# A two-layer transformer kernel: layer 2's gathers, combines, bias additions, sums and stores reordered

## The edit

Tiles 0 and 1 of batch 1 are combined around the norm of batch 0 and no longer in `LAYER2`; GpSimd issues four gathers of batch 1, not six, ahead of the first power; the four bias steps of batch 0 stand after `hi` 1 and `hi` 2; `sum` stands ahead of `y` 7; and each batch is stored in two halves, with `y_out` counted twice per batch.

```diff
-LAYER2 = ([("wt", 1)] + [("cmb", t) for t in range(NT)] + [("stats", 0), ("wt", 2), ("wt", 3)]
+LAYER2 = ([("wt", 1)] + [("cmb", t) for t in range(2, NT)] + [("stats", 0), ("wt", 2), ("wt", 3)]
...
-          + [("hi", 1), ("h", 2), ("lo", 1), ("y", 0), ("q", 1), ("hi", 2), ("cmn", 2), ("wt", 4), ("vk", 0), ("h", 3), ("lo", 2)]
+          + [("hi", 1), ("bias", 0), ("bias", 1), ("h", 2), ("lo", 1), ("y", 0), ("q", 1), ("hi", 2), ("bias", 2), ("bias", 3), ("cmn", 2), ("wt", 4), ("vk", 0), ("h", 3), ("lo", 2)]
           + [("y", 1), ("tx", 0), ("hi", 3), ("o1", 0), ("o1", 1), ("h", 4), ("tl", 0), ("lo", 3), ("y", 2)]
-          + [("o1", 2), ("o1", 3), ("bias", 0), ("hi", 4), ("bias", 1), ("h", 5), ("lo", 4), ("tx", 1), ("y", 3)]
-          + [("ot", 0), ("ot", 1), ("hi", 5), ("bias", 2), ("h", 6), ("tl", 1), ("lo", 5), ("y", 4)]
-          + [("bias", 3), ("hi", 6), ("h", 7), ("lo", 6), ("pr", 0), ("y", 5), ("hi", 7), ("pr", 1), ("lo", 7)]
-          + [("y", 6), ("pr", 2), ("pr", 3), ("y", 7), ("sum", 0), ("fin", 0)])
+          + [("o1", 2), ("o1", 3), ("hi", 4), ("h", 5), ("lo", 4), ("tx", 1), ("y", 3)]
+          + [("ot", 0), ("ot", 1), ("hi", 5), ("h", 6), ("tl", 1), ("lo", 5), ("y", 4)]
+          + [("hi", 6), ("h", 7), ("lo", 6), ("pr", 0), ("y", 5), ("hi", 7), ("pr", 1), ("lo", 7)]
+          + [("y", 6), ("pr", 2), ("pr", 3), ("sum", 0), ("y", 7), ("fin", 0)])
...
-                  24: [("st", 3), ("stats", 0)], 25: [("norm", 0)],
+                  24: [("st", 3), ("stats", 0)], 25: [("cm1", 0), ("norm", 0), ("cm1", 1)],
...
             for b in range(B):
-                sp.wait_ge(y_out, b + 2)
-                sp.dma_start(out[b].rearrange("(t p) d -> p t d", p=P), yout[:, :, :]).then_inc(stored, 16)
-            sp.wait_ge(stored, 16 * B)
+                for half in range(2):
+                    sp.wait_ge(y_out, 2 * b + half + 2)
+                    tiles = slice(half * NT // 2, (half + 1) * NT // 2)
+                    sp.dma_start(out[b].rearrange("(t p) d -> p t d", p=P)[:, tiles, :], yout[:, tiles, :])\
+                        .then_inc(stored, 16)
+            sp.wait_ge(stored, 32 * B)
...
-            for i in range(6):
+            for i in range(4):
                 pool_gather(pool, 1, i)
             pool_rstd(B + 1, 0)
-            for i in range(6, TOP * NT):
+            for i in range(4, TOP * NT):
                 pool_gather(pool, 1, i)
...
+                elif name == "cm1":
+                    dve_combine(dve, 1, k, link)
...
-                                dve.wait_ge(stored, 16 * b)
+                                dve.wait_ge(stored, 32 * b)
...
-                        ins.then_inc(y_out, 1)
+                            if t % 2 == 1:
+                                ins.then_inc(y_out, 1)
...
-                            pe.wait_ge(y_out, b + 1)
+                            pe.wait_ge(y_out, 2 * b + 1)
```

## The program it belongs to

```python
x = L0_attn_x                                  # 4 batches, 512 tokens, 256 features
xn = _layernorm(x)
x = x + _L0_attn_ref(xn, ...) + _L0_ffn_ref(xn, ...)      # layer 1, with the experts
xn = _layernorm(x)                                        # layer 2
x = x + _L1_attn_ref(xn, ...) + _L1_ffn_ref(xn, ...)
# _L1_attn_ref: q, k = relu(...); vk = v_pad @ k; out = vk @ q, divided by its last row;
#               out @ w_proj.T + b_proj
# _L1_ffn_ref:  h = square(relu(x @ w1.T)); rms_norm(h) @ w2.T, w1 and w2 ternary, 1024 hidden
```

## Baseline

| what | value |
|---|---|
| time, median of 3 runs | 798.35 us (795.14 to 799.65) |
| profiled execution: time, span | 801.3 us, 799.6 us |
| busy: TensorE matmul, VectorE, ScalarE, GpSimd | 731.5, 558.8, 380.5, 345.9 us |
| chain that ended last: TensorE, VectorE, ScalarE, issue, GpSimd | 65, 18, 6, 5, 5% |
| stretch 643 to 660 us: TensorE, VectorE, GpSimd busy | 11.93, 13.84, 12.47 of 17 us |
| stretch 661 to 666 us: TensorE busy, granted clock | 5.00 of 5 us, 0.69 |
| stretch 666 to 676 us: TensorE, VectorE, GpSimd busy | 9.98, 9.14, 7.80 of 10 us |
| store of one batch, 512 KB, issue to landing (median) | 2.9 us |

### Profiler output for the unedited kernel

One profiled execution on the slowest core, in us unless ns is written; L12 is line 12 of the kernel. 1 busy time (PEld: TensorE's weight loads), 2 busy tenths in 40 slices (PEclk: granted clock), 3 DMA queues, 4 the chain that ended last, 5 costly groups with the idle time before them and its releaser, 6 DMA issues.

```text
span 799.6 us, 13892 instructions
## 1 busy us (share of the span) xinstructions
PE 731.5 (91%) x5093; PEld 575.5 (72%) x5093; DVE 558.8 (70%) x1173; ACT 380.5 (48%) x732; POOL 345.9 (43%) x337
## 2 busy tenths in 40 slices
PE   3789998999998999999899998989999979999996
PEld 2578772688875288877348876735899958888885
DVE  7776985366698457579745788947675678786755
ACT  4245127544424734422574351186366665464453
POOL 5353144352323525323352546844033577644433
PEclk9999998999999899999899999999999999999998
DMA  5912001000200100100010041210467641100000
GB/s 194 306 49 77 1 3 37 22 1 4 72 1 3 58 2 0 45 32 1 3 58 1 1 159 67 86 49 1 128 221 240 199 125 34 53 1 27 1 27 28
DMA packets 32195, 48.35 MB, mean 60 GB/s; under 512 B 3648, under 2 KB 26752, under 8 KB 31872
## 3 DMA queue, kind: packets, MB, share of 16 engines
q1 hardware_dynamic: 28048, 38.18, 14.6%
q0 software_dynamic: 3072, 8.39, 3.3%
q10 hardware_dynamic: 1008, 0.88, 0.4%
HBM read 27.32 MB, written 19.92 MB: 59 GB/s over the span
## 4 chain that ended last, share of the span: by engine, by line
PE 65%; DVE 18%; ACT 6%; issue 5%; POOL 5%; DMA 1%; POOLq 0%; SPq 0%; DVEq 0%; ACTq 0%
PE PS L549 39%; PE PS L1967 5%; PE PS L1932 4%; PE PS L2098 3%; PE PS L1953 3%; ACT union L1467 2%; PE PS L2075 2%; PE PS L1930 2%; POOL union L1111 2%; DVE acc L654 2%; PE PS L1917 2%; DVE mx L1734 1%; DVE turned L1696 1%; DVE xn L1148 1%; DVE hid_t L640 1%
## 5 line engine op out<-in xcount | busy, mean ns | idle before, releaser
L645 POOL TENSOR_TENSOR hid_l<-hid_t,hid_h 128x512 fp32r<-128x512 f32 x64 | 88.9, 1390 | 210.6 <-ACT hid_h L635 210.5
L549 PE MATMUL PS<-xTh,Wh 128*128 128x512 f32 x256 | 112.4, 439 | 2.4 <-ACT hid_t L629 1.7
L1734 DVE TENSOR_REDUCE mx<-PS 128x1 f32<-128x384 f32 (+3 forms) x176 | 102.7, 635 | 12.9 <-PE PS L1932 12.3
L635 ACT ACTIVATE hid_h<-hid_t 128x512 fp32r<-128x512 f32 x64 | 40.4, 631 | 141.6 <-DVE hid_t L640 141.6
L549 PE MATMUL PS<-xTh,Wl 128*128 128x512 f32 x256 | 103.2, 403 | 0.0
L549 PE MATMUL PS<-xTl,Wh 128*128 128x512 f32 x256 | 102.7, 401 | 0.0
L640 DVE TENSOR_TENSOR hid_t<-hid_t,PS 128x512 f32<-128x512 f32 x64 | 43.8, 685 | 62.4 <-PE PS L549 61.9
L629 ACT ACTIVATE hid_t<-PS 128x512 f32<-128x512 f32 x64 | 37.9, 592 | 92.2 <-PE PS L549 92.2
L549 PE MATMUL PS<-Wh,hid_h 128*128 128x256 f32 x256 | 77.6, 303 | 2.4 <-POOL hid_l L645 2.4
L1467 ACT ACTIVATE union<-PS 128x512 f32<-128x512 f32 (+1 forms) x144 | 67.8, 570 | 17.1 <-PE PS L1953 16.7
L549 PE MATMUL PS<-Wl,hid_h 128*128 128x256 f32 x256 | 72.5, 283 | 0.0
(11 more groups left out here) (318 smaller groups left out, 1963.0 us busy)
## 6 DMA issues: line engine op xcount, KB each, us to landing
wraw<-w_ffn_dram SPq DMA_DIRECT2D x8, 768.0 KB, 4.9
wraw<-x_sort SPq DMA_DIRECT2D x24, 256.0 KB, 3.1
y_sort<-oTs SPq DMA_DIRECT2D x24, 256.0 KB, 2.8
x_sort<-oTs SPq DMA_DIRECT2D x1, 4096.0 KB, 15.6
unit_raw<-w_moe_dram SPq DMA_DIRECT2D x1, 3072.0 KB, 11.5
acc<-x_dram SPq DMA_DIRECT2D x4, 512.0 KB, 7.4
x_sort<-oTs SPq DMA_DIRECT2D x1, 2048.0 KB, 21.4
out_dram<-yout SPq DMA_DIRECT2D x4, 512.0 KB, 2.9
```

The source lines that it names most:

```text
L549: ins = eng.matmul(psum, lhs, rhs, start=first and n == 0, stop=last and n == 3 * len(pairs) - 1)
L635: eng.activation(hid_h[n % 2][m][:, :], hid_t[h % 2][:, :], ACT.Copy).then_inc(XS["hi_done"], 1)
L645: eng.tensor_tensor(hid_l[n % 2][m][:, :], hid_t[h % 2][:, :], hid_h[n % 2][m][:, :].bitcast(F32), ALU.subtract).then_inc(XS["lo_done"], 1)
L1734: emptied(dve.tensor_reduce(mx[:, t, h:h + len(heads)], bank[:, 0:len(heads) * w].rearrange("p (j q) -> p j q", q=w), AX.X, ALU.max), RING ...
```

## On the chip

Run time stayed within half a per cent, down by 0.48%.

The kernel after takes 792.26 us, the median of nine runs (791.09 to 795.25), against 796.83 us for nine runs of the kernel before (795.14 to 800.66). The ratio is 0.9952, with a 95% interval of 0.9929 to 0.9974: 3.8 us less, and between 2.1 and 5.7 us by the interval; the two medians by themselves lie 4.6 us apart.

A forecast was written before the change was run, and what follows sets the result against it. TensorE bounds the kernel, so only its gaps count: 2.0 us up to the first product, 0.5 for the clock, 1.0 for the bias and 0.3 for the store, about 3.8 us in sum, give 794.5 us, range 791.5 to 797.7.

The forecast's parts named there:

- The power no longer waits for gathers: First gap, layer 2: with two gathers fewer the power waits only for the variance; the norm starts 0.9 us earlier.
- Half of the combine queue goes: Second gap, behind the first transposes: half of eight combine operations go; 2.0 us up to the first product, 0.9 included.
- The lower clock behind that gap: The 5 us after the second gap, granted clock 0.69: a shorter gap may save part of that, counted 0.5 us.
- The bias moves off a low half: Third gap, where TensorE waited 1.81 us: the bias additions move to where GpSimd is idle, 1.0 us.
- The other side: Moved bias stretches four VectorE operations about 1.07 us each, early gain lost: near 802.5 us; slower by over 0.5% 0.08.
- Sums ahead of the last product: Sums placed ahead of the last product should be neutral, because the final step waits for both.
- The last store in halves: Last store goes out in halves: 0.3 us, an estimate from the 2.9 us to landing.

## Afterwards

### Why the prediction was right in its sum and wrong in some of its terms

The prediction said 794.5 us, 3.85 us less than its starting time, from shorter waits of TensorE in the first 45 us of layer 2. Measured were 3.8 us by the ratio (0.9952, 0.9929 to 0.9974) and, in profiled executions, 4.58 us in the stretch from the variance of batch 0 to the first product of batch 1 (47.18 to 42.60 us). The time itself, 792.26 us, is 2.24 us under 794.5; 1.52 of that is the starting time, 798.35 us from three runs, where nine give 796.83. By the ratio the gain is 0.48%: within 0.5%, to which the prediction gave a chance of 0.44, at the edge of faster by over 0.5%, to which it gave 0.48.

The main cause is that two tiles of batch 1 are combined around the first norm and no longer behind the transposes. With that alone the stretch fell to 43.46 us, 3.72 of the 4.58, TensorE's waits in it fell by 2.14 us (2.18 with the whole change), and the time ratio was 0.9945 (0.9921 to 0.9968). With two gathers fewer ahead of the first power as well it was 43.10 us, which is no clear difference: the same code differed by up to 0.65 us in a stage. Since the intervals of all the partial kernels overlap, the shares rest on one profiled execution each. Below, the first product is TensorE's first with the second weight matrix.

- **The power no longer waits for gathers, 0.9 us.** It was 0.95 us: the transposes start 3.61 us after the variance instead of 4.56. With two gathers fewer and nothing else changed it was 1.78 us, since there no combine stands in front of the norm. That kernel shows how little the step is worth by itself: its waits over the whole stretch fell by 0.17 us only.
- **Half of the combine queue goes, 2.0 us to the first product with the part above.** It was 2.55 us: the gap ahead of that product fell from 2.21 to 0.54 us. The waits for late gathers were only 0.22 and 0.28 us.
- **The lower clock behind that gap, 0.5 us.** This term was mis-sized. The stage from the first product to the attention products ran at a granted clock of 0.79 before and at 1.00 after; TensorE's busy time in it fell from 8.18 to 6.75 us, 1.43 us. The clock had also fallen in the last stage of batch 0 (0.77), which the prediction did not count; there it is 1.00 as well, and that stage is 0.90 us shorter.
- **The bias moves off a low half, 1.0 us.** The wait fell from 1.81 to 0.74 us, 1.07, but the stage that it closes, from the attention products on, became only 0.61 us shorter (12.66 to 12.05): a wait of 0.32 us is new in it. With the bias moved and nothing else, this stage and the last one of batch 0 were 1.58 us shorter together.
- **The other side: bias additions stretch VectorE's operations in its busiest stretch, four times 1.07 us.** The stretching came true, but less of it and in another place. Two of the four additions fell ahead of the attention products: beside them and the sums of squares two combine operations took 1.82 us instead of 0.99 and a small weight operation 0.61 instead of 0.19, and TensorE waited 0.91 us there, which the sum had left out. The other two (663.25 to 665.20 us) met a product that reads PSUM, 0.69 us as ever, and a low half of 0.84 us instead of 0.68; and the early gain was not lost. The wait isn't the bias's alone either: with everything changed but the bias it was 1.29 us and with only the two gathers fewer 1.28, from GpSimd's sums of squares; with everything changed but the gathers it was 0.76, and with the combines alone there was none.
- **Sums ahead of the last product, neutral.** In the kernel after, yes: TensorE doesn't wait there. But the reason given, that the last step waits for both, was incomplete. With everything changed but the bias TensorE waited 1.32 us in front of the sums, since GpSimd was late, and the last stage of batch 0 took 7.56 us, against 6.55 with only the gathers and combines changed, where the sums keep their old order beside the same late bias.
- **The last store in halves, 0.3 us.** It was 0. The median landing fell from 2.9 to 2.2 us for half the bytes, but from the last store's issue (795.7 and 789.3 us) to the end of the span it is 3.9 us in both. The longest landings of a store are 3.8 and 3.9 us: the longest did not get shorter with the size. The view of the stores' tile, of the kernel before:

```profile
DMA to landing us min/median/max: 2.9/2.9/3.8
```

And of the kernel after:

```profile
DMA to landing us min/median/max: 2.2/2.2/3.9
```

So the sum came out partly by luck. It counted 3.0 us of shorter waits, 0.5 for the clock and 0.3 for the store. Measured were 2.18 us of shorter waits (7.80 to 5.62 us of TensorE's idle time in the stretch), 2.40 us for the clock (39.38 to 36.98 us of busy time for the same matmuls) and nothing for the store: a clock term nearly five times too small made up for new waits that were left out and for a store term that came to nothing.

What stays open is when the clock falls. With only two gathers fewer ahead of the power, a gap of 2.18 us ahead of the first product was followed by full clock; in the kernel before, one of 2.21 us was followed by the lower one. Behind the wait of 1.81 us late in batch 0 the clock fell in the kernel before and with the combines alone, and did not in three kernels that have two gathers fewer and the bias late. With everything changed but the gathers, a gap of 2.38 us ahead of the transposes was followed by a lower clock (0.88 in that stage); in the kernel before, one of 2.24 us was not. One execution of each can't settle it, so how much of the 2.40 us belongs to the change in every execution isn't shown.

### What to carry to other kernels

When work moves on an engine off the critical path, ask of each of its operations what else runs at its new time and shares a resource with it: the gain was where TensorE waited and in its clock behind two of these waits, and the cost came from GpSimd's additions meeting VectorE operations that read SBUF. Read a gap of the bottleneck engine together with the rows behind it, since the clock may fall after it: 1.43 us of clock went with the gap of 2.21 us here. A step that is put earlier in an in-order queue is free only while what it waits for is ready, so test such a step together with what made it ready.

### What the runs showed of the hardware

A VectorE operation that reads two operands from SBUF and starts while GpSimd adds ended, in the clearest row, when GpSimd did: in the kernel with only the gathers changed, an operation that takes 0.19 us elsewhere took 1.34 and ended 0.06 us after GpSimd's pair of additions, while VectorE's product with one operand in PSUM took 0.69 us beside the sums of squares as well as without them. The Trainium skill, SBUF — State Buffer, "Who interferes with whom", says that a VectorE instruction with two SBUF inputs and a GpSimd instruction that reads SBUF exclude each other, and that the later one blocks. The trace agrees: 1.34 us instead of 0.19 with two such operands, 0.69 us either way with one. Here the operation, begun at 657.21 us, was held through both additions, of which the second began at 657.8.

A norm operation, whose one tensor operand lies in SBUF (the mean and the power are single values per row), was held too. In the kernel before, the four of batch 1 took 1.80 us beside sums of squares, the last of them 0.83 us instead of 0.41; the four of batch 0 took 1.38 us, with no addition on GpSimd. From the timelines of VectorE and GpSimd:

```profile
659.57 1.80 DVE L1148 TENSOR_SCALAR xn<-acc,mv,rstd 128x256 f32<-128x256 f32 x4
...
660.32 1.64 POOL L1630 TENSOR_TENSOR h2sum<-h2sum,h 128x256 f32<-128x256 f32 x2 [1.02 <-ACT h L1518]
```

The spread between runs of the same kernel goes with the granted clock: the nine runs of the kernel after lie at 791.09 us with a mean clock of 0.985 and at 795.25 us with 0.975, the others in order between. A hundredth of the mean clock is 4.2 us here, as much as the whole change, which is why the stages were compared and not the times.
